# Last attention chunk in part-major order, joined to the experts without a barrier, and transposing DMA loads

**Trace summary.** The page is one execution under the profiler, slowest core; times in us unless marked ns, Lnnn a source line. Parts: engine busy times, 40 slices in busy tenths (PEclk is TensorE's granted clock), DMA queues, the critical chain, the costliest instruction groups (busy, mean ns, idle before and its releaser), DMA issues. The chain is left out here.

```text
span 1226.0 us, 26328 instructions
## 1 busy us (share of the span) xinstructions
PE 1127.6 (92%) x10000; PEld 747.3 (61%) x10000; DVE 788.0 (64%) x1709; ACT 672.4 (55%) x1880; POOL 500.9 (41%) x557
## 2 busy tenths in 40 slices
PE   6899999999999999999998751699999999999996
PEld 3355655655656656556556540386958677685865
DVE  6566576586675774865766822576766667676754
ACT  4376476476476574764774601556273746537261
POOL 2133264365355444543653532315243433524242
PEclk9899999999999999999999975799999999999999
DMA  9643000001001001001002010622233242332000
GB/s 325 119 158 110 19 1 24 31 2 36 19 2 36 18 2 35 19 12 37 2 24 94 1 43 15 212 79 81 88 92 111 84 141 97 124 104 81 21 19 9
DMA packets 65294, 77.50 MB, mean 63 GB/s; under 512 B 18194, under 2 KB 56214, under 8 KB 64916
## 3 DMA queue, kind: packets, MB, share of 16 engines
q1 hardware_dynamic: 54420, 54.31, 14.1%
q0 software_dynamic: 10752, 21.54, 5.3%
HBM read 49.98 MB, written 33.78 MB: 68 GB/s over the span
## 5 line engine op out<-in xcount | busy, mean ns | idle before, releaser
L1280 ACT ACTIVATE hid<-up,b1T 128x512 f16<-128x512 f32 (+1 forms) x192 | 123.6, 644 | 197.7 <-PE up L1214 171.7
L1229 PE MATMUL down<-w,hid 128*128 128x256 f16 x1920 | 214.5, 273 | 0.0
L1214 PE MATMUL up<-xT,w 128*128 128x512 f16 (+1 forms) x1152 | 211.9, 345 | 0.0
L1026 POOL TENSOR_SCALAR_AFFINE_SELECT probT_split<-probT 128x512 f32<-128x512 f32 x128 | 100.0, 781 | 261.5 <-ACT probT L716 261.5
L1229 PEld LDWEIGHTS down<-w,hid 128*128 128x128 f16 x1920 | 187.3, 98 | 23.1
L486 PE MATMUL gen<-hT,big 128*128 128x512 f16 x768 | 186.0, 381 | 10.0 <-ACT h2T L733 4.0
L708 ACT ACTIVATE prob<-score,negmax 128x128 f32<-128x128 f32 x512 | 180.4, 373 | 7.5 <-DVE negmax L831 7.5
L1170 POOL DMA_INDIRECT out<-y,rows x80 | 80.2, 1003 | 237.4 <-DVE y L1346 225.3
L1214 PEld LDWEIGHTS up<-xT,w 128*128 128x128 f16 x1152 | 112.7, 98 | 94.4 <-issue 2.5
L1317 DVE TENSOR_TENSOR hid<-hid 128x512 f16<-128x512 f32 (+1 forms) x192 | 115.4, 606 | 80.6 <-ACT hid L1282 63.1
L826 DVE COPY_PREDICATED score<-above,score 128x512 f32<-128x512 int32 x128 | 88.5, 691 | 91.7 <-PE score L522 91.4
(11 more groups left out here) (133 smaller groups left out, 1563.1 us busy)
## 6 DMA issues: line engine op xcount, KB each, us to landing
big<-in_L_ffn_W SPq DMA_DIRECT2D x16, 1024.0 KB
slot_inputs<-empty_row SPq DMA_DIRECT2D x80, 129.5 KB, 2.5
rows<-slot_inputs SPq DMA_DIRECT2D x8, 1295.0 KB
out<-x SPq DMA_DIRECT2D x8, 512.0 KB, 3.2
x<-in_L_attn_x SPq DMA_DIRECT2D x1, 3072.0 KB, 22.6
q<-in_L_attn_Wqkv SPq DMA_DIRECT2D x2, 1024.0 KB, 7.8
kept<-out,rows POOLq DMA_INDIRECT x80
out<-y,rows POOLq DMA_INDIRECT x80
```

The source lines that it names most:

```text
L1026: pool.affine_select(out=probT_split[:, h % 2, :, 1], in_=probT[:, h % 2], pattern=[[0, TILES], [1, P]], compare_op=ALU.is_ge, fill=zero, ...
L1214: mm = pe.matmul(bank[:, 0:size], w1[:, par, kd, a, ft * P:(ft + 1) * P], xT[:, par, b * KD + kd, lo:lo + size], start=(i == 0), stop=(i = ...
L1229: mm = pe.matmul(down[n][:, s, :], hid[:, ft, a, t * P:(t + 1) * P], w2[:, par, ft, b, :], start=(i == 0), stop=(i == 3 * FT - 1))
L1280: act.activation(hid[:, ft, 0, lo:lo + size], up[ft % 4][:, 0:size], ACT.Relu, scale=1 / W_SCALE, bias=bias).then_inc(hid_hi, 1)
```

**Starting point.**

| what | before |
|---|---|
| median of three runs | 1227.62 us (1225.63 to 1230.43) |
| profiled execution | 1227.74 us, span 1226.0 us |
| TensorE (PE) busy | 1127.6 us, 92% |
| VectorE (DVE) busy | 788.0 us, 64% |
| ScalarE (ACT) busy | 672.4 us, 55% |
| GpSimd (POOL) busy | 500.9 us, 41% |
| granted TensorE clock | mean 0.968 |

**Computes.**

```python
x = L0_attn_x                                      # (2, 2048, 256)
mod = (_silu(L0_c) @ L0_wmod).reshape(2, 6, 1, -1) # sa, ca, ga, sb, cb, gb
h = _layernorm(x) * (1 + ca) + sa
x = x + ga * attn(h)       # 16 heads of 64, window of 128 keys, then Wout
h = _layernorm(x) * (1 + cb) + sb
x = x + gb * ffn(h)
# ffn, for token rows x (4096, 256):
probs = softmax(x @ gate_w.T + gate_b)             # 8 experts
topk_prob, topk_idx = top_k(probs, 2)
for c in range(2):
    idx, prb = topk_idx[:, c], topk_prob[:, c]
    pos = place of the token in its expert, by a running count
    keep = pos < 640
    xb = rows scattered to (8, 640, 256)
    hmid = relu(xb @ W1 + b1); yb = hmid @ W2 + b2
    y = y + yb[place] * (prb * keep)[:, None]
```

**Change tried.** It has three parts, and all else follows from them.

1. The last chunk (`LAST`) takes its units part by part: the first 256 tokens of all eight pairs of heads, then the last 256. Ten projection groups (`LATE`: q and k of pairs 5 to 7, four tiles of v) move from the chunk before it into its early steps. Its output product and its own router are divided into two rounds of two tiles (`NC` and `NC + 1`), the first of them during the second half of the units.
2. There is one block instead of two: each engine goes from its attention part straight to its expert part, and semaphores take the place of the barrier. The first expert's weights are split ahead of the second round of the router.
3. Expert rows come by DMA transposes from `slot_inputs` straight into `xT` (the first expert in three pieces), the twelve bytes of token and gates come by a load of their own (`tail`), and the packed rows of the first six chunks are turned by DMA transposes into `h2T`. The last two chunks are still turned on TensorE.

```diff
+            LATE = {4: qk_pair(5), 5: qk_pair(6), 6: qk_pair(7), 7: [("v", 0, 2)], 8: [("v", 0, 3)],
+                    9: [("v", 1, 2)], 10: [("v", 1, 3)]}
...
+            def unit_of(c, u):
+                return (u % PAIRS, u // PAIRS) if c == LAST else (u // 2, u % 2)
...
+            ROUTE_AT = {"stats": 4, "rstd": 5, "norm": 6, "scale": 6, "shift": 7, "token": 8, "pack": 9, "low": 9,
+                        "turn": 10, "logits": 12, "softmax": 13, "counts": 15, "slots": 16}
+            LAST_AT = {"stats": 4, "rstd": 5, "norm": 5, "scale": 6, "shift": 7, "token": 7, "pack": 8, "low": 8,
+                       "turn": 9, "logits": 10, "softmax": 11, "counts": 12, "slots": 13}
+            OUT_AT = 13
+            EARLY_AT = {"add": 15, "pack": 17, "turn": 18, "logits": 19}
...
                     for c in range(NC):
-                        if c == NC - 1:
+                        if c == LAST:
+                            sp.wait_ge(x2_sent, 16 * LAST)
+                            bank, before = group(LAST, ("v", 1, 3))
+                            sp.wait_ge(gen_full[bank], before + 1)
                             load_expert(sp, w32, 0)
                         sp.wait_ge(x2_ready, 2 * (c + 1))
                         sp.dma_start(xt[c], x[:, c * TILES:(c + 1) * TILES, :]).then_inc(x2_sent, 16)
+                        r = c + 1
+                        if r < LAST:
+                            sp.wait_ge(r_pack, r)
+                            if r > 1:
+                                sp.wait_ge(r_soft, 11 * (r - 2) + 3)
+                            for s in range(TILES):
+                                sp.dma_start(h2T[:].rearrange("p a k n -> p (a k) n")[:, :, s * P:(s + 1) * P].bitcast(U16),
+                                             packed[:, s, 0:2 * D].bitcast(U16), transpose=True).then_inc(turned, 16)
...
+                        if r < LAST:
+                            pe.wait_ge(turned, 16 * TILES * r)
...
+                            if last and i == OUT_AT:
+                                pe.wait_ge(attn_lo, PAIRS * c + PAIRS)
+                                early, early_full = claim(c, ("out", 0))
+                                project_out_tile(early, 0, range(PAIRS))
...
+                        route_exp(NC)
+                        for i in range(4):
+                            split_high_first(act, i)
+                        route_pack(NC + 1)
+                        route_part_h2T(NC + 1)
+                        route_exp(NC + 1)
...
+                        route_softmax(NC)
+                        attn_low_part(c, H - 1)
+                        route_top(NC)
+                        add_late_attention(c)
+                        part_stats(NC + 1)
+                        part_modulate(NC + 1)
+                        route_slots(NC)
+                        route_tokens(NC + 1)
+                        route_low(dve, NC + 1)
+                        route_softmax(NC + 1)
+                        route_top(NC + 1)
+                        route_slots(NC + 1)
...
-                    reciprocal_std(pool, meanvar[1], rstd[1], r_mv, r_var, r_rstd, NC)
-                    scatter(NC, range(TILES))
-                    pool.wait_ge(sent, 16 * TILES * K * NC)
+                    reciprocal_std(pool, meanvar[1], rstd[1], r_mv, r_var, r_rstd, NC + 1, slice(2, 4))
+                    scatter(NC, range(2))
+                    scatter(NC + 1, range(2))
...
                     def load_rows(e, par):
                         if e > 1:
                             all_sent(sp, DG * (e - 1))
-                        sp.dma_start(rows[:, par].bitcast(U16), rowv[bass.ds(e, 1)].rearrange("e p t d -> (e p) t d")).then_inc(rows_loaded[par], 16)
+                            sp.wait_ge(up_full, UG * e)
+                        if e == 0:
+                            for n, (lo, size) in enumerate(NPART):
+                                sp.dma_start(xT[:, par, :, lo:lo + size].bitcast(U16), xbuf[lo:lo + size, 0:2 * D], transpose=True)\
+                                  .then_inc(xT_first[n], 16)
+                        else:
+                            sp.dma_start(xT[:, par].bitcast(U16), xbuf[e * ST * P:(e + 1) * ST * P, 0:2 * D], transpose=True)\
+                              .then_inc(xT_loaded[par], 16)
+                        sp.dma_start(tail[:, par].bitcast(U16), rowv[e, :, :, 2 * D:ROW]).then_inc(rows_loaded[par], 16)
...
-                        pe.wait_ge(xT_ready, 2 + DG * e + (lo + size) // (2 * P))
+                        if e == 0:
+                            pe.wait_ge(xT_first[n], 16)
+                        elif n == 0:
+                            pe.wait_ge(xT_loaded[par], 16 * ((e + 1) // 2))
...
-                        if not last:
-                            row_transposes(e + 1, 1 - par, (0, 1))
                         go_down(e, par, 3)
-                        if not last:
-                            row_transposes(e + 1, 1 - par, (2, 3))
                         go_down(e, par, 4)
-                        if not last:
-                            row_transposes(e + 1, 1 - par, (4,))
...
-                    for i in range(4):
-                        split_high(0, 0, i)
...
+                    for i in range(4):
+                        split_low(0, 0, i)
                     dve.memset(kept[:], 0.0).then_inc(kept_clean, 1)
                     dve.tensor_tensor(gate_step[:, 0, :], modrow[:, 1, 3, :], modrow[:, 0, 3, :], ALU.subtract)
-                    for i in range(4):
-                        split_low(0, 0, i)
-                    copy_xT(0, 0, range(DG))
```

More of the change, by code:

```diff
@@ L211, in norm_stats @@
                 stand_ge(dve, (stat_sem, n))
-                for s in range(TILES):
+                for s in tiles:
                     op = dve.bn_aggr(mv[:, s, :], st[:, s, :])
@@ new lines, in projections_at, with projections_after @@
+            def projections_at(c, i):
+                if c == LAST:
+                    return LATE.get(i, [])
+                v_tiles = {12: 0, 13: 1, 14: 2, 16: 3}
+                names = [("qk"[i % 2], (i - LAG) // 2)] + ([("v", 0, v_tiles[i])] if i in v_tiles else [])
+                return [n for n in names if c != LAST - 1 or n not in LATE_NAMES]
+            def projections_after(c):
+                return [n for n in v_half(1) if c < LAST and (c != LAST - 1 or n not in LATE_NAMES)]
@@ L251, in chunk_groups, with route_at @@
+            def route_at(c):
+                return LAST_AT if c == LAST else ROUTE_AT
+            OUT_AT = 13
+            EARLY_AT = {"add": 15, "pack": 17, "turn": 18, "logits": 19}
+            def chunk_groups(c):
                 names = []
                 for i in STEPS:
-                    if not first:
-                        names += {10: route_groups[0:2], 11: route_groups[2:3], 15: route_groups[3:4]}.get(i, [])
-                    if i == 5 and not last:
-                        names += ln_groups
@@ L257, in chunk_groups @@
-                    if not last:
[L258 to L262, removed]
-            def group(c, name):
[L266 to L278, removed]
+                    names += [n for n in projections_at(c, i) if c == LAST]
@@ new lines, in chunk_groups @@
+                    if c == LAST and i == EARLY_AT["logits"]:
+                        names += [("logits_part", 0)]
+                    if i == 5 and c != LAST:
+                        names += ln_groups
+                    names += [n for n in projections_at(c, i) if c != LAST]
+                if c == LAST:
+                    return names + [("out", 1), ("out", 2), ("counts_part", 0), ("h2T_part", 1), ("logits_part", 1), ("counts_part", 1)]
+                return names + projections_after(c) + out_groups
@@ new lines, in build @@
+            orders = {c: group_order(HEAD if c < 0 else chunk_groups(c)) for c in range(-1, NC)}
+            opened = {-1: [0, 0]}
+            for c in range(NC):
+                opened[c] = [opened[c - 1][n] + orders[c - 1][1][n] for n in range(2)]
+            def group(c, name):
+                bank, before = orders[c][0][name]
+                return bank, opened[c][bank] + before
+            def unit_of(c, u):
+                return (u % PAIRS, u // PAIRS) if c == LAST else (u // 2, u % 2)
@@ L440, in mod_row_products, with attention_sync @@
                 mm.then_inc(mod_mm, 1)
-            with nc.Block() as block:
-                @block.sync
-                def _(sp):
+            if True:
+                def attention_sync(sp):
                     load_inputs(sp)
@@ L495, in project_v @@
                         for s in tiles:
-                            dst, full = claim(c, ("v", half, s))
+                            dst, full = claim(projected_in(cn, ("v", half, s)), ("v", half, s))
                             n = 0
@@ L580, in project_out, with project_out_tile, route_part_transposes @@
                             mm.then_inc(full, 1)
```

(95 more changed lines are left out.)

430 lines of the change are left out of this document (255 added, 175 removed).

**Outcome.** Change in run time: -2.9%.

The changed kernel takes 1192.03 us (median of four runs, 1191.19 to 1193.0), the kernel before 1228.61 us beside it: ratio 0.9705, with a 95% interval of 0.9683 to 0.9727. The profiled span fell from 1226.0 to 1189.4 us, by 36.5 us. VectorE's busy time fell from 788.0 to 772.3 us, ScalarE's from 672.4 to 664.5, TensorE's from 1127.6 to 1103.6.

The account below looks back on a forecast made before the run. TensorE was taken to bound a middle chunk and the experts, with a chain on one engine after another between them. Savings of 19 + 13 + 5 + 24 + 9 = 70 us gave 1158 us, between 1130 and 1195.

Parts of the forecast that it names:

- The row transposes: Experts: taking 280 of the 320 transposes, at 98 ns each, off a full TensorE is 27 us, counted as 24.
- The moved projections: Ten projection groups, 14.5 us, leave TensorE-bound chunk six for gaps in the last chunk: 13 us counted.
- the earlier output half: Last chunk: the earlier start of its output half was counted as saving 5 us.
- The router's transposes in the chunks: Chunks: 96 transposes with waits for their copies, counted as about 9 us saved.
- The stretch ahead of the experts: From last attention result to first expert product, TensorE nearly idle: 49 us become about 30, so 19 saved.
- 15 us to the scatters: Tail: the chain for two tiles still needs about 15 of the 20 us up to the first scatter.
- 5 for the scatters: Tail: four scatters take 5 us, instead of ten for eight.
- landing and load: Tail, after the last scatter: landing and the transposing load take about 8 us before the first expert product.
- The reason given first: Tail: the early half of the last chunk is routed while its late half is still in attention.
- The way to slower: Experts: 1280 transposed rows take 75 us, seven experts wait some 23 us each, about 1300 us; slower had chance 0.10.

**Why the prediction was right in its direction and too large in its size.**

The forecast was 1158 us, 70 us faster, in a range of 1130 to 1195 us; the kernel became 36.6 us faster (1192.03 us, ratio 0.9705), about half of that and near the upper end of the range. The main cause of the outcome is the turning of expert rows by the loads themselves: the kernel before with this part alone took 1212.73 us, 16.8 us less, and most of that (12.6 us by the trace) came from the experts, where TensorE was busy all of the time. The second part is the stretch between the last output product of attention and the first expert product, which shrank from 50.2 to 29.8 us in the traces; the loads alone gave 3.3 us of this. What is left of the 36.5 us by which the traced span fell, some 3 us, is the sum of gains and losses in the chunks and at the start.

**The row transposes were mis-sized.** The forecast took 280 transposes out of a full TensorE at 98 ns, the duration of one weight load, and counted 24 us. The direction was right, since TensorE is busy all of the time there and nothing else held it up. But 16 transposes had delayed the next product by only 0.89 us, 0.056 us each, which makes 15.7 us for 280, and the experts became 12.9 us shorter. About 1.2 us of the difference went in the first expert, whose products ran at a granted clock of 0.50 (1.2 GHz) for 5.7 us where it had been 3.2; 1.5 us went in two periods with a pause of TensorE, whose cause is open. The row that fixes the price is the start of the next product, not the record of a single instruction. The Trainium skill, in "TensorE: Matmul & The Clock Gate", section "Part 4: PE-mode transpose", gives about 275 ns for a transpose in one kernel's context. The trace here has 219 ns as the median duration of one, but back to back they cost a quarter of that.

**The moved projections were mis-sized most.** The forecast gave 13 us for moving ten projection groups from chunk six, bounded by TensorE, into the gaps of the last chunk, and 5 more for the earlier output half. Chunk six became 8.1 us shorter and the last chunk 5.1 us longer. With the groups back in chunk six the kernel took 1194.4 us (ratio 0.9710, 0.9690 to 0.9730): no difference that can be measured. The gaps were not free: a unit of the last chunk with two groups in it took 5.8 us where it had taken about 3.2, longer by as much as the groups take. And chunk six did not follow TensorE down: against the kernel with the groups back, 11 us of TensorE's time went and 7.7 of its length, with VectorE still at 58 of 77 us. Of the earlier output half no gain shows: without the moved groups the last chunk took 70.2 us to the end of its output product, as it did before the change (70.0). That chunk then also held the first router round, so the two were not told apart.

**The router's transposes in the chunks were mis-sized.** The forecast had 9 us for 96 transposes with their waits; five middle chunks gained 2.4 us together. With those rows turned on TensorE again the kernel took 1197.11 us (ratio 0.9744), about 5 us more; in the trace five middle chunks were 6.0 us longer than in the changed kernel, and 3.6 longer than before the change. So the loads are worth 5 to 6 us, and something else in the new chunks, put down to the later step of the logits but not run alone, takes more than half of it back.

**The stretch ahead of the experts came out right in its sum by luck, as its terms offset each other, and mostly for another reason.** 19 us were forecast, 20.3 measured. The terms named were 15 us to the scatters, 5 for the scatters and 8 for landing and load, which add up to 28 us and not to the "about 30" that was used. The first took 14.4. The four last scatters took 9.8, because VectorE's half of the weight split, now ahead of the row load, and its clearing, no longer held by a barrier, ran over them; with the clearing moved behind the scatters that step took 7.0 us. Landing and load took 5.7. The reason given first was that half of the router runs during attention. With that half moved behind the attention units the kernel took 1191.6 us (ratio 0.9691, 0.9674 to 0.9708), no slower: the stretch was 4.0 us longer in its trace, and the last chunk 0.7 us shorter, or 2.7 when held against the trace of the kernel with the barrier put back, whose granted clock there was 0.93 as well.

What brings the rest is known in part. The barrier put back cost 2 us in the runs (ratio 0.9722, with overlapping intervals) and 3.1 in the trace: 5.7 at the barrier, less what it saves the scatters. The load of transposed rows alone gave 3.3; there the first product waited for the weight split, 7.8 us behind the load in place of 4.2, so the earlier split is worth some 3.6 by that difference. The rest of the 20.3, about 10 us by subtraction (20.3 - 3.1 - 3.3 - 3.6), is put down to the last round of two tiles of 128 tokens in place of four, and to the first round that has run before it: the chain to the last places took 14.4 us and not 21.0 (17.8 with the first round moved behind the units), and the scatters without the clearing 7.0 and not 10.9. A last round of four tiles was not put back alone, so this part stays argued.

**The way to slower did not come.** It was that transposing loads of 1280 rows take 75 us. In the changed kernel they held the queue for 5.2 us as a rule and 14.4 at most, in an expert period of 52.2 us, and TensorE waited for rows once only, ahead of the first expert.

**What to carry to other kernels.**

The price of work taken off a full engine is how much later the next instruction starts because of it, which the timeline shows directly: here 56 ns for a transpose, where the record of its weight load has 98. Work moved into another stage's gaps is worth only what the two stages together lose in length: here one became 7.7 us shorter and the other 4.9 longer, and the measured time showed no difference. When a barrier goes, look which engines now run side by side on the path it closed: here a clearing that nothing on this path waited for lengthened the scatters by 2.8 us, half of the 5.7 that the barrier had cost.

**What the runs showed of the hardware.**

In the changed kernel a VectorE clearing of 128x2560 floats (2.19 us), followed by a subtraction of 0.36 us, stretched the scatter that GpSimd was issuing from 0.97 to 3.78 us; with the two moved behind the scatters it took 0.97. The two were moved together, but the trace tells them apart: the subtraction began 2.6 us after the scatter, which undisturbed would have been over by then. So it is the clearing that held GpSimd up; whether the subtraction added to it is not shown. Beside the weight split a scatter took 1.96 to 1.97 us in every kernel where the two overlap. The split reads two tiles (`big` and `w`), and the scatter reads its row numbers from a third (`send`). The Trainium skill, in "SBUF — State Buffer", section "Who interferes with whom", states that a VectorE instruction with two SBUF inputs contends with a GpSimd instruction that reads SBUF. The 1.97 us in place of 0.97 agree with it. The same section of the Trainium skill states that a VectorE instruction with at most one SBUF input, outside certain fast modes, does not contend. The clearing has no input, and the 3.78 us differ from that; here the measurement decides, and whether the clearing ran in such a mode no run shows.

Transposing loads brought the first rows no later than plain ones: the first 512 rows of the first expert landed 4.2 us after their issue, where the plain load of all 1280 rows had taken about 6 us to its first use. They hold the queue longer: 5.55 us for the three pieces of the first expert, where the plain load took 0.37.
